# A perceiver layer with mixture of experts: pad rows, weight loads and drain rearranged

## What was changed

1. No blank rows are written over whole regions any more. SyncE writes blank rows over the first 5 tiles of each region, at the start of the self-attention stage. When the counts are known, GpSimd scatters 128 blank rows behind each expert's last row: for expert 0 at the end of the drain, for the other seven at the start of the expert stage. Each region grows by one tile.
2. The three weight pieces are loaded one by one by ScalarE, each as soon as the buffer's piece has been split. Piece 0 and 1 of an expert's successor but one go out in the third and fourth tile, piece 2 in the first tile of the next expert.
3. In VectorE's tile, `move(i + 2)` comes ahead of the low part of the weights.
4. Expert 0's weights are split in the drain, into buffers that self attention shared until then.
5. In the drain the routing of the last groups is put in another order: GpSimd scatters nothing before the last groups are normed, and VectorE does most of it behind its attention work.

```diff
-        CAP = NTOK
+        CAP = NTOK + P
...
-                    sp.dma_start(xs_tiles[bass.ds(FILL * g - 2 * FILL, FILL)],
-                                 blank_dram.unsqueeze(0).to_broadcast([FILL, P, ROW])).then_inc(s_fill, DMA)
...
+        def load_piece(eng, e, c):
+            GU = DC * F
+            if c < 2:
+                eng.dma_start(raw[:, c * GU:(c + 1) * GU].rearrange("p (c f) -> p c f", c=DC),
+                              (w_gate, w_up)[c][e].rearrange("(c p) f -> p c f", p=P)).then_inc(s_raw[c], DMA)
+            else:
+                eng.dma_start(raw[:, 2 * GU:].rearrange("p (c d) -> p c d", c=FC),
+                              w_down[e].rearrange("(c p) d -> p c d", p=P)).then_inc(s_raw[c], DMA)
...
-                load_expert(sp, 0)
+                for c in range(3):
+                    load_piece(sp, 0, c)
+                for e in range(EXPERTS):
+                    first = e * (TILES + 1)
+                    sp.dma_start(xs_tiles[first:first + MIN_TILES],
+                                 blank_dram.unsqueeze(0).to_broadcast([MIN_TILES, P, ROW])).then_inc(s_fill, DMA)
...
-                        if drain and p in (5, 6):
-                            if p == 5:
-                                pool.wait_ge(s_late, 1)
-                                dma_gate(LATE)
-                            for k in range(2):
-                                scatter(late[4]["slot"][:, k, p - 5:p - 4], rows[:, LATE % 2, p - 5, :])
...
-                for u in range(2):
+                pool.wait_ge(s_late, 1)
+                dma_gate(LATE)
+                for t in range(4):
                     for k in range(2):
-                        scatter(late[4]["slot"][:, k, 2 + u:3 + u], rows[:, 2, u, :])
+                        scatter(late[4]["slot"][:, k, t:t + 1], rows[:, (LATE % 2, 2)[t // 2], t % 2, :])
...
+                pool.wait_ge(s_late, 3)
+                dma_gate(LATE + 2)
+                scatter(pad_slot[:, 0:1], blank_sb[:])
...
-                        if drain and p == 3:
+                        if drain and p == 4:
                             late_exp(0)
-                        if drain and p == 4:
-                            late_gap(0)
+                        if drain and p == 5:
+                            for c in range(3):
+                                act.wait_ge(s_raw[c], DMA)
+                                cut = slice(c * DC * F, (c + 1) * DC * F)
+                                split_hi_act(nc, w_hi[:, 0, cut], raw[:, cut]).then_inc(s_whi, 1)
...
-                        if drain and p == 3:
-                            top_two(0)
                         if drain and p == 4:
-                            gates_of(0)
-                        if drain and p == 5:
-                            slots_late(0)
+                            first_of_two(0)
...
                 run_groups(dve, group)
+                second_of_two(0)
...
-                top_two(1)
+                both_of_two(0)
+                gates_of(0)
+                slots_late(0)
+                first_of_two(1)
+                second_of_two(1)
+                both_of_two(1)
                 gates_of(1)
                 slots_late(1)
+                dve.wait_ge(s_base, LATE + 2)
+                V.tensor_scalar(pad_slot[:], base[:], row_number[:, 0:1], None, ALU.add).then_inc(s_late, 1)
+                for c in range(3):
+                    cut = slice(c * DC * F, (c + 1) * DC * F)
+                    dve.wait_ge(s_whi, c + 1)
+                    split_lo_dve(nc, w_lo[:, 0, cut], raw[:, cut], w_hi[:, 0, cut]).then_inc(s_wlo, 1)
...
+                    if e == 1:
+                        sp.wait_ge(s_scat, DMA * (4 * GROUPS + EXPERTS))
                     for i in range(0 if e else 2, MIN_TILES):
                         sp.wait_ge(s_moved, start + i)
                         load_tile(start + i, start + i + shift, s_xs)
-                    if e + 2 < EXPERTS:
-                        sp.wait_ge(s_wlo, PIECES * (e + 2))
-                        load_expert(sp, e + 2)
...
+                for e in range(1, EXPERTS):
+                    nc.gpsimd.indirect_dma_start(
+                        out=xs_dram, out_offset=bass.IndirectOffsetOnAxis(ap=pad_slot[:, e:e + 1], axis=0), in_=blank_sb[:],
+                        in_offset=None).then_inc(s_scat, DMA)
                 pool.wait_ge(s_acc_stored, GROUPS * DMA)
...
+                    kept = PIECES - 1 if e != e_before else piece - 1 if piece else None
+                    later = e + 1 if e != e_before else e + 2
+                    if kept is not None and later < EXPERTS:
+                        act.wait_ge(s_wlo, PIECES * (later - 1) + kept + 1)
+                        load_piece(nc.scalar, later, kept)
                     if piece is not None:
-                        if piece == 0:
-                            act.wait_ge(s_raw, 3 * DMA * (e + 2))
-
+                        act.wait_ge(s_raw[piece], DMA * (e + 2))
...
-                act.wait_ge(s_raw, 3 * DMA)
-                for c in range(PIECES):
-                    cut = slice(c * CUT, (c + 1) * CUT)
-                    split_hi_act(nc, w_hi[:, 0, cut], raw[:, cut]).then_inc(s_whi, 1)
...
                     xt_lo_copy(i + 1)
+                    move(i + 2)
                     if piece is not None:
                         dve.wait_ge(s_whi, PIECES * (e + 1) + piece + 1)
                         cut = slice(piece * CUT, (piece + 1) * CUT)
                         split_lo_dve(nc, w_lo[:, (e + 1) % 2, cut], raw[:, cut], w_hi[:, (e + 1) % 2, cut]).then_inc(s_wlo, 1)
-                    move(i + 2)
```

More of the change, by code:

```diff
@@ L199, in layer_kernel @@
         blank_dram = nc.dram_tensor("blank_rows", (P, ROW), F32, kind="Internal").ap()
-        FILLS, FILL = GROUPS - 3, EXPERTS * TILES // (GROUPS - 3)
-        FILL_REST = EXPERTS * TILES - FILLS * FILL
         s_blank_row, s_fill = sem("blank_rows_made"), sem("expert_rows_filled")
@@ L382, in _ @@
                 sp.dma_start(acc[NTOK:NTOK + P, :], blank_dram[:, 0:D]).then_inc(s_fill, DMA)
-                sp.dma_start(xs_tiles[FILLS * FILL:EXPERTS * TILES], blank_dram.unsqueeze(0).to_broadcast([FILL_REST, P, ROW])).then_inc(s_fill, DMA)
                 with sp.Fori(2, GROUPS - 1) as g:
@@ L832, in layer_kernel @@
         raw = sbuf(root, "e_raw", [P, 3 * DC * F])
-        s_raw = sem("e_raw_loaded")
-        def load_expert(sp, e):
-            GU = DC * F
[L837 to L842, removed]
+        s_raw = [sem(f"e_raw_loaded{i}") for i in range(3)]
+        w_hi = sbuf(root, "e_w_hi", [P, 2, 3 * DC * F], F32R)
+        w_lo = sbuf(root, "e_w_lo", [P, 2, 3 * DC * F], F32R)
+        s_whi, s_wlo = sem("e_w_hi_done"), sem("e_w_split")
+        blank_sb = sbuf(root, "blank_sb", [P, ROW])
+        pad_slot = sbuf(root, "pad_slot", [P, EXPERTS], mybir.dt.uint32)
+        def load_piece(eng, e, c):
+            GU = DC * F
+            if c < 2:
[4 more added lines that the diff above has]
+                              w_down[e].rearrange("(c p) d -> p c d", p=P)).then_inc(s_raw[c], DMA)
         with ExitStack() as ph:
-            wq_hi, wq_lo = pair_of(ph, "sq", DC * E)
-            wk_hi, wk_lo = pair_of(ph, "sk", DC * E)
+            wq_hi, wq_lo = w_hi[:, 0, 0:DC * E], w_lo[:, 0, 0:DC * E]
+            wk_hi, wk_lo = w_hi[:, 1, 0:DC * E], w_lo[:, 1, 0:DC * E]
             wv_hi, wv_lo = pair_of(ph, "sv", DC * E)
             wo_hi, wo_lo = pair_of(ph, "so", PAIRS * D)
-            xt_hi = sbuf(ph, "sxt_hi", [P, 2, DC, 2 * P], F32R)
-            xt_lo = sbuf(ph, "sxt_lo", [P, 2, DC, 2 * P], F32R)
+            xt_hi, xt_lo = [a[:, 1, DC * E:DC * E + 4 * DC * P].rearrange("p (x d t) -> p x d t", x=2, d=DC) for a in (w_hi, w_lo)]
             qt_hi = sbuf(ph, "sqt_hi", [P, 2, 2 * P], F32R)
@@ L931, in layer_kernel @@
             onesf = sbuf(ph, "r_onesf", [P, EXPERTS])
+            row_number = sbuf(ph, "r_row_number", [P, 1])
             s_rc, s_xf = sem("r_const"), sem("f_row_normed")
@@ L940, in layer_kernel @@
             OPS, FIRST, BOTH, GAP = 29, 7, 13, 16
-            R_CONSTS = 2 * EXPERTS + 8 + 8 + 5
+            R_CONSTS = 2 * EXPERTS + 8 + 8 + 8
             LATE_EXP, LATE_BOTH, LATE_GAP, LATE_OPS = 2, 14, 18, 24
@@ L1054, in route @@
                     if p == 1 and not old:
-                        if isinstance(G_, int) and G_ == 4:
-                            pool.wait_ge(s_fill, DMA * (FILLS + 2))
                         dma_gate(past)
@@ L1072, in route @@
                         slots_of(g)
+                    if p == 7 and isinstance(G_, int) and G_ == 3:
+                        pool.wait_ge(s_fill, DMA * (EXPERTS + 1))
                 def group(g, x, first, look, look2=False, drain=False):
@@ L1119, in _ @@
                                allow_small_or_imprecise_dtypes=True).then_inc(s_rc, 1)
-                G.iota(region0[:], pattern=[[TILES, EXPERTS]], base=0, channel_multiplier=0,
```

(57 more changed lines are left out.)

## What the kernel has to compute

```python
x = x + cross_attention(layernorm(x), ctx_768, Wq, Wk, Wv, Wo, bo)
x = x + causal_self_attention(layernorm(x), wq, wk, wv, wo)
h = layernorm(x)                                   # (64, 64, 256)
probs = softmax(h @ router)                        # (64, 64, 8)
w, idx = top_k(probs, 2);  w = softmax(w)
full = sum(one_hot(idx) * w[..., None])            # (64, 64, 8)
gate = einsum('BSD,EDF->BSEF', h, Wg)              # F = 512
up   = einsum('BSD,EDF->BSEF', h, Wu)
down = einsum('BSEF,EFD->BSED', silu(gate) * up, Wd)
return x + einsum('BSED,BSE->BSD', down, full)
```

## Where the time went without the edit

| | before |
|---|---|
| time, median of 3 (lowest to highest) | 2751.1 us (2750.82 to 2751.51) |
| profiled execution: its own time / its span | 2753.16 us / 2751.4 us |
| granted TensorE clock, mean | 0.907 |
| busy: PE / DVE / ACT / POOL | 2217.8 / 1556.3 / 1300.2 / 903.9 us |
| data moved by DMA | 121.77 MB |
| blank rows written into `xs` by SyncE's DMAs | 13 issues of 2517.5 KB |
| loads of tiles, `e_xs_in<-xs` | 69, 132.5 KB each, 2.1 us from issue to landing |

### Profiler output for the unedited kernel

How to read it: one execution, slowest core, us unless ns; L and a number is a source line. 1 busy time by engine, 2 the same in 40 slices (tenths; PEclk the granted TensorE clock), 3 DMA queues, 4 the chain that set the end, 5 groups by cost and what they waited for, 6 DMA issues and landing times. The chain is left out here.

```text
span 2751.4 us, 56741 instructions
## 1 busy us (share of the span) xinstructions
PE 2217.8 (81%) x19008; PEld 2017.0 (73%) x19008; DVE 1556.3 (57%) x3524; ACT 1300.2 (47%) x3925; POOL 903.9 (33%) x1396
## 2 busy tenths in 40 slices
PE   6998786886876776886776969999999974787796
PEld 5997775775775775775775859999999964675675
DVE  6675553553553553553553568888888863333332
ACT  5554443433443433443433447777777742333342
POOL 3332231231231231231231322455555552333333
PEclk9999987988988988988988989999999987999898
DMA  3111011011011011011010040000000012333324
GB/s 100 37 44 43 34 47 40 34 47 42 32 47 39 34 47 39 34 47 39 34 50 23 5 150 5 17 21 19 20 23 19 21 41 77 62 66 77 68 46 99
DMA packets 64363, 121.77 MB, mean 44 GB/s; under 512 B 6678, under 2 KB 46998, under 8 KB 63126
## 3 DMA queue, kind: packets, MB, share of 16 engines
q1 hardware_dynamic: 51558, 103.24, 11.1%
q0 software_dynamic: 12720, 17.47, 3.7%
HBM read 94.70 MB, written 65.05 MB: 58 GB/s over the span
## 5 line engine op out<-in xcount | busy, mean ns | idle before, releaser
L429 POOL TENSOR_TENSOR p_sb<-p_sb,rinv 128x512 f32<-128x512 f32 x256 | 279.0, 1090 | 711.3 <-DVE rinv L775 711.3
L572 PE MATMUL t_ps<-ident,p_sb 128*128 128x128 f32 x1024 | 160.3, 281 | 330.9 <-POOL p_sb L429 329.8
L572 PEld LDWEIGHTS t_ps<-ident,p_sb 128*128 128x128 f32 x1024 | 127.9, 145 | 364.4 <-POOL p_sb L429 335.7
L772 DVE COPY pt_sb<-t_ps 128x512 f32<-128x512 f32 x256 | 176.8, 690 | 358.6 <-PE t_ps L572 345.3
L47 ACT CAST qk_hi<-qk_ps 128x512 fp32r<-128x512 f32 x218 | 129.6, 594 | 452.6 <-PE qk_ps L67 443.7
L684 ACT ACTIVATE p_sb<-s_ps,nmax 128x256 f32<-128x256 f32 x512 | 238.0, 470 | 198.5 <-DVE nmax L750 194.7
L750 DVE TENSOR_REDUCE nmax<-s_ps 128x2 f32<-128x512 f32 x256 | 176.1, 688 | 206.2 <-PE s_ps L67 201.9
L1084 POOL TENSOR_TENSOR sp_sb<-sp_sb,srinv 128x512 f32<-128x512 f32 x128 | 133.1, 1040 | 230.6 <-DVE srinv L1432 228.6
L1332 ACT ACTIVATE sp_sb<-sm_sb,snmax 128x128 f32<-128x128 f32 x512 | 199.4, 390 | 5.6 <-DVE snmax L1443 2.5
L48 ACT ACTIVATE q_sb<-m_ps 64x256 fp32r<-64x256 f32 x256 | 96.8, 378 | 165.1 <-PE m_ps L67 161.3
L53 POOL TENSOR_TENSOR cx_hi<-ctx_raw,zero 128x512 fp32r<-128x512 f32 x32 | 33.2, 1039 | 428.2 <-DMA ctx_raw<-in_ctx_t 428.1
(11 more groups left out here) (339 smaller groups left out, 7793.8 us busy)
## 6 DMA issues: line engine op xcount, KB each, us to landing
xs<-blank_rows SPq DMA_DIRECT2D x13, 2517.5 KB
e_xs_in<-xs SPq DMA_DIRECT2D x69, 132.5 KB, 2.1
ctx_raw<-in_ctx_t SPq DMA_DIRECT2D x32, 256.0 KB, 3.1
ctx_raw<-in_ctx_t SPq DMA_DIRECT2D x64, 128.0 KB, 3.6
x_ring<-in_x SPq DMA_DIRECT2D x16, 256.0 KB, 2.8
x_mid<-x_ring SPq DMA_DIRECT2D x16, 256.0 KB, 48.8
e_raw<-in_gate SPq DMA_DIRECT2D x8, 512.0 KB, 3.8
e_raw<-in_up SPq DMA_DIRECT2D x8, 512.0 KB, 4.7
```

Source lines behind the costliest of these rows:

```text
L429: nc.gpsimd.tensor_tensor(prob, prob, inv, ALU.mult).then_inc(norm_done, 1)
L572: mm = pe.transpose(t_ps[:, k * P:(k + 1) * P], p_sb[:, (p - 3) % 4, k * P:(k + 1) * P], ident[:])
L772: nc.vector.tensor_copy(pt_sb[:, PT_SLOT[(p - 3) % PAIRS], :], t_ps[:]).then_inc(t_done, 1)
```

## Timing with the edit

Change in run time: -16.4%.

The changed kernel takes 2298.1 us (median of 4, 2297.5 to 2300.6) against 2751.0 us for the kernel before on the same chips: a ratio of 0.8357, with a 95% interval of 0.8342 to 0.8371. It is 453 us faster where 78 were forecast.

The account below looks back on a forecast made before the run. In the expert stage, one tile follows another on TensorE, with waits priced by gate-matmul spacing. 2751.1 - 86.6 (waits) + 12 (slower adds) - 3 (ahead of the stage) = 2673.5 us; predicted 2673, range 2656 to 2700.

Parts of the forecast that it names:

- The blank fill of the first stage: First stage: the blank fill competes with nothing on its path, so removing it gains 0 us.
- The spacing in the expert stage: Expert stage: gate matmuls 6.78 and 15.22 us apart instead of 5.07 cost 86.6 us over plain tiles, most recoverable.
- The 12 us given back by slower adds: Expert stage: with weights landing during tiles, some adds into `acc` take longer, 2 us for each of six experts.
- the strongest way to a slower kernel: Expert stage: adds stretched to 6.4 us pace all 67 tiles, 89 us more, ending near 2755; slower had chance 0.03.
- the 3 forecast: Ahead of the expert stage: expert 0's low split, 3.50 us, leaves the chain; counted as 3 us gained.
- the price of the scatters: Ahead of the expert stage: 12 scatters together behind a later slot computation, plus one of pads, within the 3 us net gain.

## Afterwards

### Why the prediction was wrong

**The main cause.** The kernel became 453 us faster, and about 357 us of it come from taking the 13 fills of blank rows out of the first stage. A fill was one DMA of 19 tiles of blank rows. While it ran alone, the DMA engines were busy for 0.06 of their time, which is one engine of 16, at 27 GB/s: about 95 us for 2.5 MB, in a loop whose turn of two tiles needs only 74.5 us. The loads of context and of x and the stores that follow are spread over several engines: without a fill ahead of it a context load of 256 KB lands in 2.9 us, which is 90 GB/s, more than three engines at 27 GB/s would carry. That the fill's engine is among them, and that they are complete only when its share is, is inferred from how late they landed behind a fill, up to 85.1 us. So each turn took 102.9 us. With fills of 16 tiles and the same bytes in all, the kernel before took 2394.0 us instead of 2751.0; with 17 tiles, which like 19 is a prime above 16, 2617.7 us. With the fills of 19 put back into the changed kernel it took 2651.3 instead of 2298.1 us. By the Trainium skill ("DMA: Bandwidth & Descriptors", the section on why a DMA increments its semaphore by 16), the generator uses the largest number up to 16 that divides the slowest dimension of both sides; all three sizes agree with that here, 1 engine for 19 and 17, and for 16 a busy share of 0.69 of 16 engines, 11 on average.

**The step that failed: "The blank fill of the first stage competes with nothing on its path: 0."** The prediction put this term at nothing without giving a reason. The stage's mean DMA share of about 0.1 looks like spare bandwidth, but one engine that never rests shows as 0.06. The page before held three lines against that step: GpSimd waited 428.1 us for `ctx_raw` loads; a store of 256 KB had a median of 48.8 us to landing while the 256 KB context loads had 3.1; and the PE slices of that stage stood mostly at 6 to 8 tenths, with the clock falling with them. The same bytes in fills of 16 tiles, spread over the engines, cost nothing that shows: the turn then took 74.5 us, as in the changed kernel. The wait of 428.1 us stood in a line of GpSimd, an engine at 33% busy, where it is easily passed over; but that line splits the context for TensorE. What the runs showed in place of the 0 is 357 us.

**The spacing in the expert stage: right.** While the next expert's weights were split, the gate matmuls of three tiles stood 6.78, 6.78 and 15.22 us apart instead of 5.07. By that, six experts were to give back 13.6 us each and a seventh 5.1, 86.6 us in all. The stretch from the first to the last tile's gate matmul fell from 431.2 to 338.0 us, by 93.2; the 66 steps in it average 5.12 us, against 5.07 on a plain tile. Most of the remaining 6.6 us are the six steps that follow the 15 us ones. They took 5.9 to 7.0 us instead of 5.07, since TensorE came out of a wait of 10 us at the lower clock (the first six gate matmuls behind one took 2.18 us instead of 1.40), and they had not been counted. Of the two causes, the row move's place was worth 45 us (2343.1 us with it put back alone) and the weight loads' place another 52 (2395.0 with both put back). The 45 exceed the 21 x 1.7 = 36 us read from the spacing, since waits in successive tiles also brought the clock down to 0.51 at the start of some tiles, which then took 8.5 us.

**The 12 us given back by slower adds: wrong, about 0.** The prediction expected the adds of results to take longer once weights land while tiles run. The median add took 3.8 us in both kernels, with the weights' loads in flight too, and in the 250 us in the middle of the stage TensorE was busy for 249.3. With it falls the strongest way to a slower kernel, adds stretched to 6.4 us; its terms (2751.1 - 86.6 - 3 + 89) add up to 2751 us and not to the 2755 that it gave.

**The drain: gained, but 0.5 us of the 3 forecast.** The low split of expert 0's weights left the chain, and from the issue of the first tile's load to the first gate matmul it is now 4.5 us instead of 6.9. But 13 scatters stand in a row on GpSimd from 1904.5 to 1922.7 us, and that load waits until GpSimd is done behind them: it goes out 45.2 us after the last softmax exponential instead of 43.3. So the price of the scatters was put too low, 0.5 us where 1.9 were paid. That the whole self-attention stage became 2.1 us shorter, near the 3 forecast, is luck: 1.6 of it came ahead of this stretch, and no run shows why. No run took this part alone.

**The range** of 2656 to 2700 left no room for a gain in the first stage. Even without that gain it was a little too high: the changed kernel with the fills left in took 2651.3 us in one run, 22 us under the 2673 forecast, mainly the 12 us of slower adds that did not come and the 6.6 us of slow steps that were not counted. Four fifths of the gain lay in the stage that was put at 0.

### What to carry to other kernels

Before a DMA in a loop is called free, find a stretch in which it runs alone and divide its bytes by the rate seen there. A mean DMA share of 1/16 that never rests was a single engine here, saturated, and the spread loads behind it waited. Give the outer dimension of a bulk transfer a count that 16 divides; here 16 tiles instead of 19 in one line were worth 13% of the kernel. And whenever a change removes something, look up who waited for its neighbours in the queue, with the median time to landing of equal sizes beside each other, also when the waiting engine is mostly idle.

### What the runs showed of the hardware that was not expected

- Engines per DMA: eight fills of 5 tiles (in the changed kernel, from 1270 to 1305 us) showed a share of 0.30 to 0.34, five engines, at 125 to 139 GB/s; 19 and 17 tiles 0.06 to 0.07 at 26 to 30 GB/s; 16 tiles 0.69 to 0.75 at 250 to 277 GB/s.
- A second queue does not get around a busy engine. Issued by ScalarE, the fills of 19 tiles still held SyncE's store for 29 us instead of 2.2. The Trainium skill ("DMA: Bandwidth & Descriptors", "Issuing engines are not separate DMA queues") says that DMAs of all issuing engines run on the same 16 engines and interleave; this run agrees, with the interleaving slow: in 45 us 34 packets of 1.5 KB went through beside 34 fill packets of 34 KB, and the kernel took 2689.1 us against 2751.0.
- SyncE's own issue was held up: two context loads took 8.47 and 3.67 us to issue behind a fill, and 0.49 and 0.55 in the changed kernel. No run tested why.
- While it waited for loads TensorE's granted clock fell to 0.50 (1.2 GHz), and over the first stage it averaged 0.88; without the waits that mean was 1.00 (2.4 GHz). The same 19,008 matmuls were busy for 2217.8 us before and 2174.7 after.
